# Graph stage in 98 steps of 17 chunks, summed in a ring of columns aligned with the node tiles

**Profiler page.** One profiled execution on the slowest core, in us unless ns is written; L12 is line 12 of the kernel. 1 busy time (PEld: TensorE's weight loads), 2 busy tenths in 40 slices (PEclk: granted clock), 3 DMA queues, 4 the chain that ended last, 5 costly groups with the idle time before them and its releaser, 6 DMA issues. The chain is left out here.

```text
span 2859.9 us, 59857 instructions
## 1 busy us (share of the span) xinstructions
PE 2465.4 (86%) x13777; PEld 2066.9 (72%) x13777; DVE 1996.9 (70%) x7088; ACT 1003.8 (35%) x2850; POOL 1968.2 (69%) x2094
## 2 busy tenths in 40 slices
PE   5767888888898989898888888888898898876999
PEld 4556777777786777777777777777777777743888
DVE  5874678777787877777777777777777787753111
ACT  2331134343343433343443434343343434341222
POOL 5664777777777777777777777777777777720333
PEclk9886999999999999999999999999999999995999
DMA  7994545454544455454545445454445444431776
GB/s 204 229 213 158 153 130 135 130 137 126 134 134 132 132 136 137 129 137 132 132 131 134 132 130 139 127 140 130 136 128 137 134 130 132 133 81 58 241 242 204
DMA packets 239278, 412.27 MB, mean 144 GB/s; under 512 B 45424, under 2 KB 157232, under 8 KB 237905
## 3 DMA queue, kind: packets, MB, share of 16 engines
q0 software_dynamic: 95904, 232.95, 32.0%
q1 hardware_dynamic: 143026, 175.34, 20.3%
HBM read 303.08 MB, written 105.05 MB: 143 GB/s over the span
## 5 line engine op out<-in xcount | busy, mean ns | idle before, releaser
L1118 POOL DMA_INDIRECT a_rows<-table,a_idx x1665 | 1634.5, 982 | 508.1 <-issue 446.8
L1321 PEld LDWEIGHTS ap_chunk<-a_spot,a_rows 128*128 128x128 f32 x6660 | 1001.2, 198 | 526.6 <-DVE a_spot L1221 242.1
L1321 PE MATMUL ap_chunk<-a_spot,a_rows 128*128 128x128 f32 x6660 | 1071.2, 286 | 272.0 <-DVE a_acc L1242 210.9
L1302 PE MATMUL ap_acc<-w_sb,a_acc 128*128 128x256 f32 x3552 | 995.6, 394 | 0.0
L1242 DVE TENSOR_TENSOR a_acc<-a_acc,ap_chunk 128x256 f32 x1665 | 686.4, 412 | 179.4 <-PE ap_chunk L1321 170.2
L1221 DVE TENSOR_SCALAR a_spot<-a_count,a_kd 128x128 f32<-128x128 f32 x1665 | 505.5, 304 | 349.5 <-issue 287.1
L1302 PEld LDWEIGHTS ap_acc<-w_sb,a_acc 128*128 128x128 f32 x3552 | 613.7, 198 | 40.6 <-issue 0.7
L1229 DVE SCALAR_TENSOR_TENSOR a_hits<-a_count,a_kd,a_hits 128x128 bf16<-128x128 f32 x1554 | 535.2, 344 | 0.0
L830 ACT ACTIVATE s_ex<-s_lg,s_least 128x64 f32<-128x64 f32 x784 | 261.3, 334 | 440.8 <-DVE s_least L792 440.6
L1150 ACT ACTIVATE a_res<-ap_acc 128x256 f32<-128x256 f32 x111 | 42.8, 386 | 633.2 <-PE ap_acc L1302 633.2
L1523 POOL TENSOR_TENSOR o_xb<-o_sl,o_bo 128x256 f32<-128x256 f32 x98 | 71.2, 727 | 239.7 <-PE op_T L1536 125.9
(11 more groups left out here) (152 smaller groups left out, 1847.4 us busy)
## 6 DMA issues: line engine op xcount, KB each, us to landing
o_sl<-mid SPq DMA_DIRECT2D x98, 384.0 KB, 3.3
a_rows<-table,a_idx POOLq DMA_INDIRECT x1665, 2.8
mid<-s_sw SPq DMA_DIRECT2D x98, 256.0 KB
sums<-a_res POOLq DMA_DIRECT2D x111, 128.5 KB
s_m<-sums SPq DMA_DIRECT2D x98, 128.5 KB
s_bs<-base SPq DMA_DIRECT2D x98, 128.0 KB
mid<-s_xs SPq DMA_DIRECT2D x98, 128.0 KB
out<-o_ot SPq DMA_DIRECT2D x98, 128.0 KB, 2.1
```

The costliest lines, as they stand in the source:

```text
L1118: pool.indirect_dma_start(out=rows[:, b, c, :], out_offset=None, in_=table, in_offset=bass.IndirectOffsetOnAxis(ap=idx[:, b, c:c + 1], axi ...
L1302: e = nc.tensor.matmul(p_acc[:, b, 0:D], acc[:, b, n, :], w_sb[:, n // R, n % R, :], start=(n == 0), stop=(n == DH * R - 1))
L1321: m = nc.tensor.matmul(p_chunk[:, (place * CH + c) % CR, h * P:(h + 1) * P], rows[:, b, c, h * P:(h + 1) * P], spot[:, c % SR, :], start=T ...
```

**Old kernel.**

| what | value |
| --- | --- |
| time, median of 3 runs | 2870.8 us (2868.43 to 2880.18) |
| span of the profiled execution | 2859.9 us |
| TensorE busy, whole span | 2465.4 us (86%) |
| VectorE busy, whole span | 1996.9 us (70%) |
| ScalarE busy, whole span | 1003.8 us (35%) |
| GpSimd busy, whole span | 1968.2 us (69%) |
| 1000 to 2400 us: TensorE busy | 1251.01 of 1400 us, granted clock 0.96 |
| 60 to 150 us (first pass): DMA engines busy | 0.90, 224 GB/s |
| VectorE add of one chunk into the accumulator, mean | 412 ns |
| VectorE pass over 128x512, mean | 673 to 681 ns |
| VectorE: `spot`, `hits` of one chunk, mean | 304 ns, 344 ns |

**Task.**

```python
h = layernorm(x)
hW = einsum('nd,rde->rne', h, weight)                 # 8 types
m = segment_sum(hW[edge_type, src], dst)
deg = maximum(segment_sum(ones, dst), 1)[:, None]
x = x + h @ sl_w.T + sl_b + m / deg
# then, of the new x, normalized: x_mid = xn @ W_x + b_x, 8 heads of 64
slice_weights = softmax((x_mid @ W_slice + b_slice) / temp)
slice_token = einsum('hnc,hng->hgc', fx_mid, slice_weights)    # over all nodes
# a small attention over the 64 slice tokens, then, for all nodes,
x = x + (slice_weights blended with its result) @ W_out + b_out
```

**Change tried.**

`prepare` keeps only the normalization (ScalarE writes the rows now) and the edge lists; `base` and `sums` are no longer written there. The weights are loaded and prepared in the main pass, after its first step. Edges now go in 98 steps of 17 chunks. There is one accumulator, a ring of 7 x 128 columns plus 16, in which step and node tile have the same place; the messages of a tile are taken from its 128 columns two steps later and stay in PSUM, where VectorE reads them. The degree comes from a 257th weight column, so `hits` and its product go away. A tile's own product is made in the main pass from a row block of the table. `spot` is built for 4 or 5 chunks at once. The start column is read into a register chunk by chunk. The gathered rows have one buffer of 17 chunks instead of two of 15.

```diff
-CH = 15
+CH = 17
+TPB = 7
+LAP = TPB * P
+RING = LAP + LOC
+BATCHES = ((0, 4), (4, 8), (8, 12), (12, CH))
...
+    TURN_AT, OWN_AT, MSG_AT, MSG_SPAN = -2, 1, 2, 11
+    XO_AT, DEG_AT, RDEG_AT, XS_AT = 13, 14, 15, 16
+    STATS_AT, AGGR_AT, VAR_AT, RSTD_AT, XN_AT = 17, 18, 19, 22, 23
+    XT_AT, LG_AT, BIAS_AT, LEAST_AT = 24, 26, 29, 30
+    INV_AT, REAL_AT, SW_AT, SUM_AT, TOK_AT, TOK2_AT = 35, 36, 37, 39, 38, 40
...
+    def tiles_at(i, place):
+        found = []
+        for back in (-1, 0, 1, 2):
+            t = i * TPB + (place - 2 - back)
+            if isinstance(i, int) and not 0 <= t < TILES:
+                continue
+            found.append((t, (place - 2 - back) % TPB, back * CH))
+        return found
...
+    def copy_hT(act, t):
+        act.wait_ge(hT_ps, t + 1)
+        behind(act, own_ps, t)
+        nc.scalar.activation(hT[:, :, :], p_x[:, 0:D].rearrange("p (h n) -> p h n", h=DH), ACT.Copy).then_inc(hT_ok, 1)
...
+    def tile_pe(pe, t, k, n, apart):
+        if n == TURN_AT:
+            behind(pe, xo_ok, t)
+            behind(pe, xT_ok, t - (1 if apart else 0))
+            pe.wait_ge(h_in, t * 16 + 16)
+            for h in range(DH):
+                e = nc.tensor.transpose(p_x[:, h * P:(h + 1) * P], ht[:, h * P:(h + 1) * P], ident[:, :])
+            e.then_inc(hT_ps, 1)
+        if n == OWN_AT:
+            pe.wait_ge(sl_ok, SL_DONE)
+            pe.wait_ge(hT_ok, t + 1)
+            for h in range(DH):
+                e = nc.tensor.matmul(p_x[:, D:2 * D], hT[:, h, :], slT[:, h, :], start=(h == 0), stop=(h == DH - 1))
+            e.then_inc(own_ps, 1)
...
         @block.scalar
...
+                def clear(t, k):
+                    act.wait_ge(msg_ps, t + 1)
+                    nc.scalar.activation(acc[:, :, k * P:(k + 1) * P], zeros.rearrange("p (a n) -> p a n", n=P), ACT.Copy).then_inc(cleared, 1)
...
+                def beside(i, place, last):
+                    g = i * TPB + place
+                    work = tiles_at(i, place)
...
+                        lists(g + 2, (place + 2) % TPB)
+                    for t, k, n0 in work:
+                        if n0 == CH:
                             deviation(act, t)
                             copy_xT(act, t)
                             exponentials(act, t)
+                    for t, k, n0 in work:
+                        if n0 == 0:
+                            clear(t, k)
+                    for t, k, n0 in work:
+                        if n0 == -CH:
+                            copy_hT(act, t)
...
         @block.vector
...
+                def build(g, place, b, fresh):
+                    c0, c1 = BATCHES[b]
...
+                    nc.vector.tensor_tensor(spot[:, c0:c1, :],
+                                            count.rearrange("p (a n) -> p a n", a=1).to_broadcast((P, c1 - c0, P)),
+                                            kd[:, place, c0:c1].rearrange("p (c a) -> p c a", a=1).to_broadcast((P, c1 - c0, P)),
+                                            ALU.is_equal).then_inc(built, 1)
...
+                        for c in range(CH):
+                            for b in range(len(BATCHES)):
+                                if c == 1 + 4 * b:
+                                    if b < len(BATCHES) - 1:
+                                        build(g, place, b + 1, early)
+                                    elif not (last and place == TPB - 1):
+                                        build(g + 1, (place + 1) % TPB, 0, False)
+                            at = offset(g * CH + c)
+                            add(g, c, at, early)
+                            for t, k, n0 in work:
+                                tile_dve(dve, t, k, n0 + c, 1)
...
         @block.tensor
...
+                def messages(t, k, n, lap):
+                    part = n - MSG_AT
...
+                        pe.wait_ge(added, min(t + 2, TILES) * CH if isinstance(t, int) else (t + 2) * CH)
...
+                    for j in range(part * DH * R // MSG_SPAN, (part + 1) * DH * R // MSG_SPAN):
+                        e = nc.tensor.matmul(p_acc[:, 0:MW], acc[:, j, k * P:(k + 1) * P], w_sb[:, j // R, j % R, :],
+                                             start=(j == 0), stop=(j == DH * R - 1))
...
+                def chunk(g, c, early):
+                    q = g * CH + c
...
+                    pe.wait_ge(gathered[c], g * 16 + 16)
+                    if not (early and c < 3):
+                        pe.wait_ge(added, q + 1 - (3 if c >= 3 else (2, 2, 5)[c]))
+                    for h in range(DH):
+                        e = nc.tensor.matmul(p_chunk[:, c % 3, h * P:(h + 1) * P], rows[:, c, h * P:(h + 1) * P],
+                                             spot[:, c, :], start=True, stop=True)
+                    e.then_inc(summed, 1)
...
+                        for c in range(CH):
+                            chunk(i * TPB + place, c, first and place == 0)
+                            beside(i, place, c)
```

More of the change, by code:

```diff
@@ L31 @@
 NP = TILES * P
-CH = 15
-WIN = P
+CH = 17
 LOC = P // R
[L35 to L44, removed]
+STEP = CH * P
+TPB = 7
+MC = TPB * CH
+PREPS = TILES // TPB
+CHUNKS = TILES * CH
+EP = CHUNKS * P
+assert TPB * PREPS == TILES and PREPS % 2 == 0 and EP >= E and MC <= P and LOC * R == P
+LAP = TPB * P
+RING = LAP + LOC
+AHEAD = 3
 PAD_TYPE = 64
[L46 to L50, removed]
+EARLIEST, LATEST = -1, 2
+TAIL = 4
+CHECKS = 4
+TRASH = NP + P
 MROWS = NP + 2 * P
-TRASH = NP + P
 MW = D + 1
 MP = 261
-LATE_PARTS, LATE = 8, DH * R * WIN
-ZERO = (MROWS * MP // P - LATE_PARTS * LATE) // PREPS
-assert (ZERO * PREPS + LATE_PARTS * LATE) * P == MROWS * MP
+CLEAR = DH * R * P
+GENERAL_PARTS = [(at, min(CLEAR, MROWS * MP // P - at)) for at in range(0, MROWS * MP // P, CLEAR)]
+assert MROWS * MP % P == 0
+BATCHES = ((0, 4), (4, 8), (8, 12), (12, CH))
 H, C, G = 8, 64, 64
@@ L190, in prepare @@
+    over = sb(scope, "p_over", [MC, CHECKS])
+    worst = sb(scope, "p_worst", [MC, CHECKS])
+    bad = sb(scope, "p_bad", [MC, 2])
+    p_cols = ps(scope, "pp_cols", [P, 512])
+    p_bad = ps(scope, "pp_bad", [P, 512])
     const_ok = sem("const_ok")
     masks_ok = sem("masks_ok")
[L192 to L198, removed]
@@ L199, in prepare @@
-    rel_in = sem("rel_in")
+    first_ok = sem("first_ok")
+    rest_ok = sem("rest_ok")
+    x_in = [sem(f"x_in{b}") for b in range(2)]
+    raw_in = sem("raw_in")
+    rows_ok = sem("rows_ok")
+    edge_ok = sem("edge_ok")
+    cols_ps = sem("cols_ps")
+    cols_ok = sem("cols_ok")
     stats_ok = sem("stats_ok")
@@ L265, in load_edges @@
                     sp.dma_start(raw[:, n, :], edges(a, turn, shift)).then_inc(raw_in, 16)
[L267 to L273, removed]
-            load_edges(0)
[L275 to L291, removed]
+            load_x(0, 0)
+            load_edges(0)
+            load_x(1, 1)
             def turn(i, first, last, j, b, final):
@@ L352, in _ @@
-            nc.gpsimd.memset(zero[:, :], 0.0).then_inc(zero_ok, 1)
-            pool.wait_ge(weights_in, 16 * (DH + 1))
-            def add_x(i, b, k):
-                pool.wait_ge(own_copied, i * TPB + k + 1)
-                pool.wait_ge(xb_ok, i * TPB + k + 1)
-                nc.gpsimd.tensor_tensor(own[:, b, k, :], own[:, b, k, :], xb[:, k, :], ALU.add).then_inc(own_ok, 1)
-            def turn(i, first, last, j, b, final):
-                for k in range(TPB):
-                    if not first:
-                        add_x(i - 1, 1 - b, k)
-                        pool.wait_ge(own_ok, (i - 1) * TPB + k + 1)
-                    pool.wait_ge(x_in[b][part_of(k)], j * 16 + 16)
-                    nc.gpsimd.tensor_tensor(xb[:, k, :], x_t[:, b, k, :], slb[:, :], ALU.add).then_inc(xb_ok, 1)
@@ L370, in _ @@
-            several(pool, PREPS // 2, pairs(turn))
-            for k in range(TPB):
-                add_x(PREPS - 1, 1, k)
+            for n in range(1, TPB):
+                if n > 1:
+                    pool.wait_ge(first_ok, n - 1)
+                nc.gpsimd.affine_select(out=first_at[:, :], in_=first_at[:, :], compare_op=ALU.is_gt,
+                                        fill=float((n + EARLIEST) * P), base=n * CH, pattern=[[0, 1]],
+                                        channel_multiplier=-1).then_inc(first_ok, 1)
@@ L386, in convert, with edge_lists @@
                     dve.wait_ge(cols_ps, i)
-                    dve.wait_ge(planes_ok, i * 2)
+                    dve.wait_ge(edge_ok, i * EDGE_OPS)
                 nc.vector.tensor_copy(rows[:, :, :], raw[:, :, :]).then_inc(rows_ok, 1)
-            def order(i, first):
+            def edge_lists(i, first):
+                done = i * EDGE_OPS
+                window = rows[:, 0, 0:1]
                 dve.wait_ge(rows_ok, i + 1)
                 if not first:
-                    dve.wait_ge(bad_added, i + 1)
+                    dve.wait_ge(worst_ok, i + 1)
@@ new lines, in edge_lists @@
```

(231 more changed lines are left out.)

801 lines of the change are left out of this document (297 added, 504 removed).

**Forecast.** It took a 25.8 us chain through ScalarE, TensorE and VectorE to bound each of 98 steps. Its sum 2871 + 265 + 25 - 100 - 35 - 25 gave about 3000 us; predicted 2995, range 2880 to 3080.

**Outcome.** New time over old: 1.0523, so slower.

The changed kernel takes 3018.49 us (median, 3014.8 to 3020.08) against 2869.61 us before: ratio 1.0523, 95% interval 1.049 to 1.0556. It is slower by 149 us.

What follows compares the result with a forecast made beforehand.

Steps and rivals of the forecast that it cites:

- the chain above: Main-pass step: ScalarE's late hT copy, TensorE's work, VectorE's next minimum in series; 6.5 + 16 + 3.3 = 25.8 us, +265 in all.
- ScalarE's chain: ScalarE in each step: exponentials 4.2 us, clear of 2048 columns 1.9, copy of hT about 0.4, together 6.5 us.
- From the own product to chunk 12: TensorE in each main-pass step: 16 us of work between these two points.
- From chunk 12 to the first exponential: VectorE in each step: some 3.3 us for two adds, one build and three passes to the next minimum.
- the first steps: Start of the main pass: steps without tile work save 25 us.
- The removed stop of VectorE: Main pass: VectorE's 3.3 us standstill per group, loading fifteen start columns, goes; a single load takes 0.29 us.
- The first pass: Pass before the main pass, near the DMA limit: drops base and clearing writes, 258 us becomes about 155, -100.
- The weights inside the main pass: Main pass: preparing the weights there adds 25 us.
- The tail: After the last chunk: the remaining work is some 35 us shorter.
- The strongest rival: Main pass: hT copy arrives in time, steps run at TensorE's 20.5 us, about 2520 us; chance of faster 0.20.

**Why the prediction was right.**

**The main cause.** ScalarE, in order, copies hT only after the exponentials of another tile and the clear of 2048 columns. TensorE needs that copy at chunk 1 of the next step, early, with all the messages of the step behind it. It stood there for about 2.5 us in 85 of the 98 steps (214.5 us in all), and afterwards ran for some microseconds at the lower clock. With the copy put ahead of the exponentials, and nothing else changed, the kernel took 2689.6 us instead of 3018.5: this one order costs 329 us, more than twice the 149 us by which the change made the kernel slower. With ScalarE's order left as it was and the own product asked for at chunk 5 instead of chunk 1, it took 2687.8 us. The rest of the change is a gain of about 180 us, which no run divides among its parts.

**The forecast was 2995 us, range 2880 to 3080; measured 3018.5 us.** Its mechanism was the chain above: copy late, TensorE standing, then its messages, then VectorE up to the next minimum, from which the exponentials start again. That mechanism held. That the period it gave, 25.8 us, is also the mean distance of the steps (95 steps from about 242 to 2692 us) is luck: a part that the forecast did not have, the fall of TensorE's clock, is worth about 2 us a step, and two parts that it had too large made up for it. In the step read, which takes 25.4 us:

- *ScalarE's chain, forecast 6.5 us.* It took 4.83 us, from 1506.49 to 1511.32. The exponentials had been sized as 8 x (334 + 187) ns = 4.2 us, the sum of mean durations. But each read of the accumulator overlaps the activations on both sides of it (the read starts at 1506.75, the activation before it ends at 1506.84, and there the next one starts); the activations start 0.33 us apart, so eight take 2.7 us. The distance between starts, not the mean duration, was the number to use, as the forecast had done for TensorE. With the shorter chain TensorE stood for the copy for 2.46 us, where the forecast's terms (6.5 less 2.6 us of chunks) give 3.9.
- *From the own product to chunk 12, forecast 16 us of TensorE's work.* It took 16.75 us. A kernel with five unused matmuls of 256 columns put ahead of the wait, which took 2878.5 us in all, ran the same stretch at full clock in 15.2 us (1508.27 to 1523.44). So the work was put too high by 0.8 us, and the forecast had no term for the clock: a fall to half behind the standstill, 1.6 us in this step and 2.1 us on average (25.8 us a step against 23.7 with the clock kept up, in the steps without a turn of the loop).
- *From chunk 12 to the first exponential, forecast 3.3 us.* 3.65 us (1502.84 to 1506.49).

Without the missing term, the measured parts give 4.83 + 0.14 (from the copy's end to the own product) + 15.2 + 3.65 = 23.8 us, and with it 25.8. In the whole sum the main pass was forecast 265 us longer (+265 for the steps, +25 for the weights, -25 for the first steps) and came out about 272 us longer; its start was forecast 100 us earlier and came 107 us earlier; the tail was forecast 35 us shorter and was 7 us shorter. The largest miss is the tail, 28 us.

**The removed stop of VectorE.** Forecast: fifteen start columns loaded together stop VectorE for 3.3 us a group, one alone takes 0.29 us and does not. Right as far as the duration goes: 0.30 us each, and with the copy in time the main pass is shorter than before (about 2212 against 2265 us) although TensorE has the own product on top. No run put the old load back alone.

**The first pass, forecast -100 us,** because the writes of `base` and of the cleared sums go and the pass was near what the DMA engines gave. Measured -107 us (first start column read at 153.6 instead of 260.7 us). Not all of it is those writes. Before, the products of the weights stood between the first pass and the main pass, from 231.2 to 254.5 us; they are now in the main pass. Some 23 us of the 107 are that move. The other 84 go with the own product and the writes together: the DMA engines were busy 0.90 of the time from 150 to 232 us before and 0.58 from 20 to 153 us after. No run took these parts alone.

**The weights inside the main pass, forecast +25 us.** The stretch from their first product at 178.2 us to the end of the last at about 213 us is some 35 us. Set against the 23 us that the move took off the front, it cost some 12 us in all; 8 us of the stretch (178 to 186) are products of the type weights that the kernel before did not have. TensorE waits for VectorE between these small products (1.02, 2.66, 0.79 and 1.31 us), and the window from 177 to 230 us has a granted clock of 0.77. The first three steps without this stretch took 53 us instead of three times 25.8, so the 25 us saved there were right (24).

**The tail, forecast -35 us.** From the last chunk to the last product over the node tiles it is 58 us (2692 to 2749) against 65 us before (2526 to 2591): 7 us saved. This is the term that failed. Each step left there still runs through the chain of one tile, and in two of them TensorE stood 4.66 and 5.11 us for the copy of hT and its own product then took 2.04 us again.

**The strongest rival,** that the copy arrives in time and steps run at TensorE's rate, 2520 us, did not hold for the change as made. The kernel with the copy first shows what it would have been: 2690 us. By the forecast's own terms steps of 20.5 us give about 2480 us (2871 - 254 + 25 - 100 - 35 - 25) and not 2520, and its own count of TensorE's work was 19.7 us a step. The distance to 2690 is mostly the step itself, about 22.3 us, of which 1.4 us lie in three short waits of TensorE for VectorE (0.26, 0.68 and 0.46 us in the step read), and 0.3 us come from the turn of the loop of seven steps: TensorE stands 3.3 to 3.9 us there, the profile names no releaser, and that step takes 24.6 us instead of 22.05.

**A rival put up for the experiments,** that the load per chunk and the single buffers made the chunks slower, fell: all of them are in the two kernels of 2690 us, the one with the copy first and the one with the own product at chunk 5.

**What to carry to other kernels.**

When work is moved between in-order engines, list for each hand-over what its producer does just before it: a 0.36 us copy behind 4.5 us of unrelated work held up the busiest engine, and either four chunks of slack for the reader or another order of three calls gave back 11% of the time. Compare the moment when an input was ready (in the step read the transposes ended at about 1506.4) with the moment when it was used (1510.96); where they are far apart, it is the order and not the speed that costs. Size a run of small instructions by the distance between their starts and not by the sum of their mean durations, which here gave 4.2 us for 2.7.

**What the runs showed of the hardware.**

The price of a standstill of TensorE was larger than its length here. The windows of the changed kernel show 2 us with almost no matmul, after 4 us in which it was busy for 2.93 us, and behind them a granted clock of 0.57, mostly the lower of its two levels, for 4 us; in it products of 256 columns then start 0.9 us apart instead of 0.44. Filling the wait with matmuls whose result nobody reads took the kernel from 3018.5 to 2878.5 us, 140 us less with more work. Steps without a turn of the loop took 25.79 us, 23.72 with the wait filled and 22.05 with the copy first: of the 3.74 us between the first and the last, 2.07 went to the lower clock and only 1.67 to the standing itself. Shortening the wait to 0.65 us, by putting the clear of 2048 columns behind the copy, brought the mean clock from 0.91 to 0.97. The thin stretch alone did not bring the clock down: with the copy first TensorE was busy for 2.92 of 4 us at the same place, no standstill followed, and the clock stayed at 1.00.

The Trainium skill, page "TensorE: Matmul & The Clock Gate", Part 1, says that "the default state is throttled, and activity releases the throttle". The traces agree as to activity: 0.57 behind the standstill, 1.00 after some 4 us of work, 1.00 behind the same wait filled with work. What the state is by default they do not show.

The kernel before had such falls too. In one of its groups TensorE was busy for 0.81 us of 3 while the start columns were loaded, and from the second window below on the clock fell, to 0.50 in the third:

```profile
1509.00:1512.00 3.00, 0.81 (x6) 0.39 (x4) 0.70 (x4) 0.05 (x1) 2.40 (x3) 1.00 0.60 97
1512.00:1514.00 2.00, 1.61 (x9) 1.51 (x10) 2.00 (x9) 0.00 (x0) 1.46 (x2) 0.93 0.42 121
1514.00:1517.00 3.00, 3.00 (x13) 2.73 (x12) 2.26 (x9) 0.00 (x0) 2.32 (x3) 0.50 0.62 174
```

Its mean from 1000 to 2400 us was 0.96, so the removed stop was probably worth a little more than its 3.3 us; no run shows this alone. A load of one register took 0.30 us and a load of fifteen 3.4 us, and in the group read VectorE had no instruction for 3.33 us.
